# Decoder kernel with two expert layers: the blocks of both expert layers end without GpSimd's drain

### What is the reference?

```python
# layer 0
x = layernorm(x + L0_attn(x));  x = layernorm(x + L0_xattn(x, ctx))
x = layernorm(x + L0_moe(x))     # 16 experts of 176, 4 of them a token, and 2 shared experts
# layer 1
x = layernorm(x + L1_attn(x));  x = layernorm(x + L1_xattn(x, ctx))
x = layernorm(x + L1_moe(x))     # 8 experts of 1024, 2 of them a token

def L0_moe(x):                   # the first expert layer
    scores  = softmax(x @ Wg.T)
    combine = top 4 of 16 experts out of the best 2 of 4 groups, weights = scores
    h = silu(x @ W1[e].T) * (x @ W3[e].T)
    return sum_e combine[:, e] * (h @ W2[e].T) + shared(x)

def L1_moe(x):                   # the second expert layer
    wgt, idx = top_k(softmax(gelu(x @ rw1) @ rw2), 2)
    Ye = gelu(x @ w1[e] + b1[e]) @ w2[e] + b2[e]
    return sum_k wgt[k] * Ye[idx[k]]     # + a constant term of each used expert
```

### What was edited?

Two of the four blocks are opened with `no_gpsimd_drain=True`. In these GpSimd goes to the barrier at the block's end without a drain; the other engines drain as before, and the barrier stays. `layer0` and `layer1` are as they were.

```diff
@@ moe0
-        with nc.Block() as block:
+        with nc.Block(no_gpsimd_drain=True) as block:
             @block.sync
             def _(sp):
...
```

### What did one profiled run look like?

How to read it: one execution, slowest core, us unless ns; L and a number is a source line. 1 busy time by engine, 2 the same in 40 slices (tenths; PEclk the granted TensorE clock), 3 DMA queues, 4 the chain that set the end, 5 groups by cost and what they waited for, 6 DMA issues and landing times. The chain is left out here.

```text
span 1125.9 us, 28716 instructions
## 1 busy us (share of the span) xinstructions
PE 1040.4 (92%) x10230; PEld 807.9 (72%) x10231; DVE 507.5 (45%) x1375; ACT 497.3 (44%) x1278; POOL 442.1 (39%) x563
## 2 busy tenths in 40 slices
PE   8888988889889899999968999998799999999998
PEld 4466766656544677777537777876689899999997
DVE  2365565755486133333627677657555500000513
ACT  2444445445433243333326566675444333333333
POOL 3023130311137886767846666523613000200534
PEclk9999999999999899999979999998899999999999
DMA  6089549331085465565446111000477455655763
GB/s 214 34 296 361 172 137 365 100 103 59 2 300 127 139 200 173 154 187 157 123 157 237 46 43 45 26 21 5 148 225 229 152 184 183 194 181 166 226 223 99
DMA packets 117327, 174.30 MB, mean 155 GB/s; under 512 B 17216, under 2 KB 94896, under 8 KB 115760
## 3 DMA queue, kind: packets, MB, share of 16 engines
q1 hardware_dynamic: 93440, 134.63, 37.0%
q0 software_dynamic: 9696, 26.75, 7.6%
q10 hardware_dynamic: 14080, 11.36, 3.1%
HBM read 104.15 MB, written 67.24 MB: 152 GB/s over the span
## 5 line engine op out<-in xcount | busy, mean ns | idle before, releaser
L3307 PE MATMUL bank<-w,m_HT 128*128 x624 | 141.0, 380 | 0.0
L3307 PEld LDWEIGHTS bank<-w,m_HT 128*128 128x128 f32 x624 | 115.9, 191 | 14.0
L3142 ACT ACTIVATE m_HT<-bank,m_b 128x128 f32<-128x128 f32 x312 | 88.8, 369 | 76.6 <-PE bank L3293 76.6
L1925 PE MATMUL bank<-m_W,m_XGT 128*128 x256 | 87.0, 463 | 0.2 <-ACT m_XGT L1755 0.2
L3106 POOL DMA_INDIRECT m_GA<-ys,r_pos x32 | 31.4, 980 | 129.7 <-SPq L3062 120.7
L1503 POOL DMA_INDIRECT GA<-ys,r_pos x64 | 64.9, 1014 | 34.1 <-issue 17.6
L1688 POOL DMA_INDIRECT xs<-X,r_pos x64 | 63.8, 997 | 29.7 <-DVE r_pos L1182 14.5
L3293 PE MATMUL bank<-m_XGT,m_w1a 128*128 128x128 f32 x640 | 74.8, 275 | 0.7 <-PEq L3247 0.7
L1755 ACT ACTIVATE m_XGT<-bank 128x256 f32<-128x256 f32 x72 | 27.6, 383 | 107.5 <-DVE m_US L1844 99.9
L3293 PEld LDWEIGHTS bank<-m_XGT,m_w1a 128*128 128x128 f32 x640 | 73.0, 192 | 1.1 <-ACTq L3155 1.1
L3293 PE MATMUL bank<-m_XGT,m_w 128*128 128x128 f32 x608 | 71.0, 275 | 0.0
(11 more groups left out here) (521 smaller groups left out, 2341.3 us busy)
## 6 DMA issues: line engine op xcount, KB each, us to landing
m_w1a<-in_m_w SPq DMA_DIRECT2D x20, 1024.0 KB, 5.2
m_w<-in_m_w SPq DMA_DIRECT2D x19, 1024.0 KB, 5.2
xs<-zeros SPq DMA_DIRECT2D x1, 9216.0 KB, 31.8
ys<-zeros SPq DMA_DIRECT2D x1, 9216.0 KB, 32.0
ys<-m_US ACTq DMA_DIRECT2D x72, 128.0 KB
m_GS<-xs SPq DMA_DIRECT2D x65, 128.0 KB
w<-in_m_w SPq DMA_DIRECT2D x8, 1024.0 KB, 14.8
xs<-zeros SPq DMA_DIRECT2D x1, 7296.0 KB, 25.4
```

The source lines that it names most:

```text
L1925: last = nc.tensor.matmul(BU[b % 2][:, 0:IW], XGT[:, b % 2, m * P:(m + 1) * P], W13[:, m, bass.ds(e, 1), :], start=m == 0, stop=m == KC - 1)
L3142: last = nc.scalar.activation(HT[:, b % 2, at, :], BU[i][:, c * P:(c + 1) * P], ACT.Gelu, bias=b1[:, b % WB, at:at + 1])
L3307: last = nc.tensor.matmul(BY[b % 2][:, 0:DIM], HT[:, b % 2, c, :], w2[:, bass.ds(e, 1), c, :], start=c == 0, stop=c == CH - 1)
```

### How long did it take before?

| | |
|---|---|
| median of three runs | 1133.44 us (1133.18 to 1135.53) |
| the profiled execution | 1128.04 us, span 1125.9 us |
| busy in the span | PE 1040.4 us (92%), DVE 507.5, ACT 497.3, POOL 442.1 |
| granted TensorE clock, mean | 0.983 of full speed |
| `moe0` block ends | 579.1 us |
| `layer1` block ends | 820.2 us |
| `moe1` block ends | 1125.8 us |

### Did it help?

About level: a run takes 0.48% less time than it did.

The kernel after takes 1126.58 us (median of 12 runs, 1122.80 to 1128.98) against 1130.78 us for the kernel before in the runs beside it (median of 12, 1129.04 to 1137.38). The ratio is 0.9952, with a 95% interval of 0.9934 to 0.9970: about 5.4 us less (3.4 to 7.5 by the interval). The ratio is worked out from all the timed runs and not from the two medians, which lie 4.2 us apart. The profiled execution took 1126.42 us, its span is 1124.2 us.

A forecast was written before the change was run, and what follows sets the result against it. At the end of the first expert layer only GpSimd's drain was taken to bound the kernel. 8.7 - 6.8 + 1.1 = 3.0 us less, clock terms about cancelling, gave 1130.4 us, range 1121.0 to 1132.8.

The forecast's parts named there:

- the barrier at the end of the first expert layer would open 8.7 us earlier: End of first expert layer: without GpSimd's 8.9 us drain the barrier opens at about 570.4, taking 8.7 us off the path.
- a drain's time goes by GpSimd's DMAs since the last drain, landed or not: All four GpSimd drains: 0.83 us plus about 0.075 us for each DMA since the last drain, though nearly all had landed.
- all of it is handed on to the next drain: End of second attention layer: drain covers 144 DMAs, takes about 11.6 us instead of 3.6, and 6.8 us come back.
- the clock terms cancel: Up to 2 to 3 us of clock gained behind the first expert layer, similar loss behind the second attention layer.
- 1.1 us go at the kernel's end: Kernel's end: GpSimd's drain ran to 1125.7 with SyncE through at 1124.4, so removing it saves 1.1 us.

### Why was the prediction right in its mechanism and its range, and wrong in three sizes?

The forecast was 1130.4 us against 1133.4, 3.0 us less; measured were 1126.58 us and about 5.4 us less (ratio 0.9952, 0.9934 to 0.9970). The direction and the range held. **The main cause of the gain is the removed drain at the end of the first expert layer.** It took 8.9 us and held the other engines for 8.7 of them with nothing running; with that drain alone taken out the ratio was 0.9957 (0.9941 to 0.9973). About 4.5 us of this was lost again, since the drain of the second attention layer then had to clear a part of what was left: 3.0 us of pause and 1.5 us of slower clock. With one more drain put into a wait of GpSimd's inside that layer the pause and the slower clock were gone, and the ratio was 0.9913 (0.9885 to 0.9941, from four executions, so that the two intervals still overlap).

**That the barrier at the end of the first expert layer would open 8.7 us earlier: right in kind, the size depends on GpSimd's own work.** The first expert layer took 257.5 us from barrier to barrier instead of 264.8, 7.3 less. Once the drain is gone, GpSimd's last additions to X are the end of the stage, 3 us after the other engines, and they lay 1.4 us later in their stage than in the profile before. In the four other kernels without this drain, whose code up to this barrier is the same, the stage took 255.7 to 258.0 us. So 6.8 to 9.1 us went against the one profile before, and the spread is one of executions.

**That a drain's time goes by GpSimd's DMAs since the last drain, landed or not: right up to 108 of them.** The drains of GpSimd measured in six kernels (before, after and four variants):

| DMAs issued since the last drain | where | drain, us |
|---|---|---|
| 0 | end of first attention layer | 0.84 |
| 16 | end of second attention layer, with a drain in GpSimd's wait inside the layer | 1.92 |
| 36 | end of second attention layer, before; the same with a drain at the layer's start | 3.56 |
| 54, six of them stores of twice the size | end of second expert layer, before (5.29 where only the first expert layer's drain was gone) | 5.28 |
| 108 | end of first expert layer, before | 8.90 |
| 108 | same DMAs, but drained behind the barrier, as the first instruction of the second attention layer | 8.90 |
| 128 | in a wait of GpSimd's inside the second attention layer | 6.41 |
| 144 | end of second attention layer, after | 7.50 (7.35 with the first expert layer's part alone) |
| 198 | end of second expert layer, no drain at the two block ends before it | 8.56 |

Up to 108 this is 0.84 us and 0.068 to 0.076 us each for the row transfers. The Trainium skill, page "Perfetto Trace Analysis", section "Sequencer-only Instruction (DRAIN, etc)", says that such a record starts only when all its semaphores are satisfied and ends with execution. The trace agrees, in that the 8896 ns came out the same in two places with different work around them, as they would not if the drain had waited for the other engines.

**That all of it is handed on to the next drain: wrong, and this was the most mis-sized step.** The prediction had the drain of the second attention layer at 11.6 us with 6.8 exposed. It took 7.50 us with 3.0 exposed. An estimate at the mean rate of the drain of 108, (8.90 - 0.84) / 108 = 0.0746 us, is (7.50 - 0.84) / 0.0746: it cleared some 89 of 144, so 55 had gone before. The same sum gives 75 of 128 in GpSimd's wait inside the layer, 53 gone, while a drain at the layer's start found all 108. (If the scatters, which are the oldest, count the 0.068 us of the drain of 16, nearer 60 had gone.) So about half was cleared between these two points, in which GpSimd issued 20 gathers, and the trace shows no time of GpSimd's for it. Source view of all 64 gathers (min/median/max ns), of which these 20 are the last, before and after:

```profile
L1503 POOL DMA_INDIRECT GA<-ys,r_pos x64: 940/1008/1182, 439.8 to 702.7; - x64
```

```profile
L1503 POOL DMA_INDIRECT GA<-ys,r_pos x64: 944/1008/1183, 444.0 to 697.5; - x64
```

GpSimd's idle time ahead of these 20 gathers is the same too. Waits view, before and after alike (us in total, times, longest):

```profile
POOL GA L1503 <- issue: 4.8, 20, 0.3
```

From the barrier to the drain GpSimd took 236.2 us before and 236.5 after, where 55 at the drain's rate would be 4.1 us; this alone proves little, as GpSimd waits for other engines in this layer, once for 12.6 us, and a cost could hide there. What starts the clearing was not tested. Time or idling alone does not do it: what was pending in the wait inside the layer cost 5.57 us (6.41 - 0.84) and the 16 scatters issued behind it 1.08 (1.92 - 0.84), together 6.65, and with the whole change the drain at the layer's end, 60 us later, took 6.66 (7.50 - 0.84). By this sum next to nothing went in these 60 us, with the 12.6 us wait in them. The Trainium skill, page "DMA: Bandwidth & Descriptors", section "SWDGE vs HWDGE vs iDMA", says that GpSimd appends descriptors for its DMAs to rings in a reserved piece of SBUF. A ring that fills and is cleared past a certain count would be one explanation of the 55, a guess that no run here tests.

**That the clock terms cancel, 2 to 3 us gained at one pause and as much lost at the other: wrong.** Behind the first expert layer the granted clock stayed as it was (0.84 against 0.83 over 20.9 us), where TensorE still paused 4.6 us instead of 10.1. In two of the other kernels without this drain GpSimd finished that stage level with the others and TensorE paused 1.5 us; there the clock was 0.91 over the first 20 us, and the second attention layer's other engines were through 1.0 us sooner (240.0 against 241.0 us behind the barrier). Behind the second attention layer the clock fell from 1.00 to 0.72 over the first 10 us, with TensorE idle ahead of it, and the next stage's first gather came 1.5 us later behind its barrier; with one more drain put into GpSimd's wait inside the layer the clock was 1.00 and the gather 144.2 us behind the barrier against 143.8 before. The Trainium skill, page "TensorE: Matmul & The Clock Gate", section "Part 1: The HAM clock gate (the "warmup" mystery)", says that the gate has two states and that recent activity picks one. The trace agrees for this pair, 0.72 behind the pause and 1.00 without it. But a kernel with no drain of GpSimd's at this barrier had 0.83 with no wait of TensorE's over 1.0 us around it, which the pauses alone do not explain.

**That 1.1 us go at the kernel's end: right, and too small to time.** Before, the last drain ended 1.3 us behind SyncE's; after, the barrier follows SyncE by 0.2 us. With only the first expert layer's drain gone the ratio was 0.9957, against 0.9952 with both.

Put together from the pair of profiles: 7.3 + 1.1 gained, 3.0 + 1.5 given back, 3.9 us net (the three stages took 3.7 us less). With the 6.8 to 9.1 us of all the kernels without that drain it is 3.4 to 5.7; the timed runs say 5.4, with an interval from 3.4 to 7.5. That the forecast of 3.0 came as near is in part luck, as its errors had opposite signs: the handed-on part cost 3.8 us less than forecast, the barrier of the first expert layer brought 1.4 us less in this pair, and 1.5 us of clock were lost that it took to cancel.

### What carries over to other kernels?

A drain of GpSimd's at a block's end is worth finding in the source view of the block's line, for the busy shares don't show it: here it held four engines for 8.7 us. Count GpSimd's DMAs since the last drain before taking one away, since a good part of the cost lands on the next. A good place for a drain is a wait of GpSimd's that is longer than it: 6.4 us in a 12.6 us wait cost nothing, and the ratio went from 0.9952 to 0.9913 (four executions). A pause taken from one barrier and put at another is not the same pause: look at the clock behind both.

### What was not expected of the hardware?

- A drain with more DMAs behind it can be the shorter one: 8.90 us after 108, 6.41 after 128, 7.50 after 144, 8.56 after 198.
- The clearing of some 55 DMAs between the 108th and the 128th shows neither in the gathers that GpSimd issued there (at most 1183 ns against 1182) nor in its idle time ahead of them (4.8 us for 20 in both kernels).
- The first 10 us of the second expert layer ran at 0.83 in the kernel without a GpSimd drain at the barrier ahead of it, where TensorE's longest wait around the barrier was 1.0 us; in three other kernels, the one before among them, with a longest wait of 0.75 us there, it was 1.00. The cause stays open.
